# Two table loads, a GpSimd wait, finer kernel sums and a residual add moved within a two-layer vision tower

### What is the reference?

```python
h = h + _L0_attn_ref(_layernorm(h), ...)      # gated rotations, a scan over tokens
h = h + _L0_ffn_ref(_layernorm(h), ...)
#   S = softmax(x @ Wg); G, I = top_k(S^T, k)          8 experts, k = 16 tokens each
#   hmid = gelu(x[I] @ W1 + b1); out = hmid @ W2 + b2
#   new_x = scatter_add(G * out at I)
h = h + _L1_attn_ref(_layernorm(h), ...)
#   V = exp(dt * Lambda * ell); K = einsum('hn,hnl->hl', C * B, V).real
#   y = irfft(rfft(x) * rfft(K)) + x * D
h = h + _L1_ffn_ref(h, ...)                   # 64 experts, two for each token
```

### What was edited?

ScalarE loads the table for logarithms ahead of its last residual copy instead of behind it, and the table for gelu ahead of the gather copies instead of at the first gelu. GpSimd waits for the route (`route0`) before the last three operations on `UU` and the products. After the route TensorE runs one warming product instead of four, and after the experts two fewer. The kernel is summed in eight parts, the last of them during the third normalisation, and its transpose and transform move there too, to another bank. `h1` is added to the scattered result by VectorE as it leaves the PSUM, not by an identity product. The fold of the last column comes behind all four normalisations, and TensorE waits for `ks` at 3 before the first forward product.

```diff
-KSUM = (0, 13, 26, 39, 52, T)
+KSUM = (0, 8, 16, 24, 32, 40, 48, 56, T)
...
             pe.wait_ge(s["xtms"], 4)
             tr(PS[0:T, 4, 0:128], rt0[:, 5, :], ident).then_inc(s["pt_ps"], 1)
-            keep_warm(7, 4)
+            keep_warm(7, 1)
...
-            pe.wait_ge(s["kpads"], 1)
-            tr(PS[0:T, 1, 0:128], kern[:, :], ident).then_inc(s["k_ps"], 1)
-            pe.wait_ge(s["moe_in"], 16 * 2)
-            mm(PS[:, 3, 256:256 + E1], wrT, cbT, start=True, stop=True)
-            pe.wait_ge(s["ks"], 1)
-            mm(PS[:, 3, 0:128], cst[0:T, C_DFT:C_DFT + 128], kT, start=True, stop=True)
-            mm(PS[:, 3, 128:256], cst[0:T, C_DFT + 128:C_DFT + 256], kT, start=True, stop=True)\
-                .then_inc(s["k_ps"], 1)
-            keep_warm(0, 2)
-            pe.wait_ge(s["ybs"], 4)
-
             def behind_choice(g):
 
-                mm(PS[:, g, 0:CT], ident, h1[:, cs(g)], start=True, stop=False, skip_group_check=True)
+                if g < 2:
+                    pe.wait_ge(s["ybs"], g + 1)
+                else:
+                    pe.wait_ge(s["selg"], 4 + g - 1)
                 for b in range(g * CI, g * CI + CI):
-                    last = mm(PS[:, g, tile4(b)], Yb[:, b, :], selG[:, g, tile4(b)], start=False,
-                              stop=b % CI == CI - 1, skip_group_check=True)
+                    last = mm(PS[:, g, tile4(b)], Yb[:, b, :], selG[:, g, tile4(b)], start=True, stop=True)
                 last.then_inc(s["h2_ps"], 1)
 
+            def kernel_rows():
+
+                pe.wait_ge(s["moe_in"], 16 * 2)
+                mm(PS[:, 4, 384:384 + E1], wrT, cbT, start=True, stop=True)
+                pe.wait_ge(s["kpads"], 1)
+                tr(PS[0:T, 4, 0:128], kern[:, :], ident).then_inc(s["k_ps"], 1)
+
+            def kernel_spectrum():
+
+                pe.wait_ge(s["ks"], 1)
+                mm(PS[:, 4, 128:256], cst[0:T, C_DFT:C_DFT + 128], kT, start=True, stop=True)
+                mm(PS[:, 4, 256:384], cst[0:T, C_DFT + 128:C_DFT + 256], kT, start=True, stop=True)\
+                    .then_inc(s["k_ps"], 1)
...
                 if c + 2 < NC:
                     behind_choice(c + 2)
+            pe.wait_ge(s["xnr"], 9)
+            kernel_rows()
             variance(2, NC - 1)
             for c in range(NC):
                 pe.wait_ge(s["xnr"], 8 + c + 1)
                 for b in range(c * CI, c * CI + CI):
                     last = tr(PS[0:T, c, tok4(b)], xn[:, im(b)], ident)
                 last.then_inc(s["xs_ps"], 1)
+                if c == 1:
+                    kernel_spectrum()
...
+            pe.wait_ge(s["ks"], 3)
             forward(0)
...
             nc.scalar.activation(pC, pC, ACT.Sin, scale=-TWO_PI, bias=vec(V_HPI)).then_inc(s["trg"], 1)
+            nc.scalar.preload_act_table_set("natural_log_exp_and_others")
             residual1(NC - 1)
-
-            nc.scalar.preload_act_table_set("natural_log_exp_and_others")
             for c in range(NC):
                 squares(1, c)
...
+            nc.scalar.preload_act_table_set("gelu_and_others")
             for g in range(NC):
                 act.wait_ge(s["ga_ps"], g + 1)
...
-            for g in (0, 2):
+            for g in (0, 1):
                 act.wait_ge(s["yt_ps"], g + 1)
...
+            def kernel_sum(k):
+
+                lo, hi = KSUM[k], KSUM[k + 1]
+                dve.wait_ge(s["prods"], -(-hi // PB))
+                return v.tensor_reduce(kern[:, lo:hi], prod[:, lo:hi, :], AX, ALU.add)
+
             for e in range(E0):
                 outputs(e)
-                if 1 <= e <= 5:
-                    lo, hi = KSUM[e - 1], KSUM[e]
-                    dve.wait_ge(s["prods"], -(-hi // PB))
-                    last = v.tensor_reduce(kern[:, lo:hi], prod[:, lo:hi, :], AX, ALU.add)
-                    if e == 5:
-                        link(last)
-                        v.tensor_tensor(kern[:, 0:1], kern[:, 0:1], col(DD), ALU.add).then_inc(s["kpads"], 1)
-            dve.wait_ge(s["k_ps"], 1)
-            v.tensor_copy(kT, PS[0:T, 1, 0:128]).then_inc(s["ks"], 1)
-            for g in (1, 3):
+                if e < E0 - 1:
+                    kernel_sum(e)
+            for g in (2, 3):
                 dve.wait_ge(s["yt_ps"], g + 1)
                 v.tensor_copy(Yb[:, CI * g:CI * g + CI, :], PS[:, 4 + g, :].rearrange("p (b d) -> p b d", b=CI))\
-                    .then_inc(s["ybs"], 1)
-            dve.wait_ge(s["k_ps"], 2)
-            v.tensor_copy(wc[:, :], PS[:, 3, 256:256 + E1]).then_inc(s["ks"], 1)
-            v.tensor_copy(kf.rearrange("p k d -> p (k d)"), PS[:, 3, 0:256]).then_inc(s["ks"], 1)
-
-            def h2_copy(c):
+                    .then_inc(s["selg"], 1)
+            def h2_sum(c):
                 dve.wait_ge(s["h2_ps"], c + 1)
-                v.tensor_copy(h2[:, cs(c)], PS[:, c, 0:CT]).then_inc(s["h2s"], 1)
-
-            h2_copy(0)
-            h2_copy(1)
-            for c in range(NC):
-                if c + 2 < NC:
-                    h2_copy(c + 2)
-                normalise(2, c)
+                v.tensor_tensor(h2[:, cs(c)], PS[:, c, 0:CT], h1[:, cs(c)], ALU.add).then_inc(s["h2s"], 1)
+
+            def fold_last_column(c):
+
                 dve.wait_ge(s["xnr"], 8 + c + 1)
                 ends = [z[:, c * CT + T - 1:(c + 1) * CT:T] for z in (xn, h2)]
                 v.scalar_tensor_tensor(ends[1], ends[0], kern[:, 0:1], ends[1], ALU.mult, ALU.add).then_inc(s["h2f"], 1)
+
+            h2_sum(0)
+            h2_sum(1)
+            for c in range(NC):
+                if c + 2 < NC:
+                    h2_sum(c + 2)
+                if c == 2:
+                    link(kernel_sum(E0 - 1))
+                    v.tensor_tensor(kern[:, 0:1], kern[:, 0:1], col(DD), ALU.add).then_inc(s["kpads"], 1)
+                if c == 3:
+                    dve.wait_ge(s["k_ps"], 1)
+                    v.tensor_copy(kT, PS[0:T, 4, 0:128]).then_inc(s["ks"], 1)
+                normalise(2, c)
+
+            for c in range(NC):
+                fold_last_column(c)
+            dve.wait_ge(s["k_ps"], 2)
+            v.tensor_copy(kf.rearrange("p k d -> p (k d)"), PS[:, 4, 128:384]).then_inc(s["ks"], 1)
+            v.tensor_copy(wc[:, :], PS[:, 4, 384:384 + E1]).then_inc(s["ks"], 1)
...
             link(p.tensor_tensor(UU[:, :, 0, :], t0, t1, ALU.subtract))
+            pool.wait_ge(s["route0"], 1)
             p.tensor_tensor(t0, va[1], fac(10), ALU.mult)
```

More of the change, by code:

```diff
@@ L544, in _, with image_rows @@
             pe.wait_ge(s["ffn0_in"], 32)
+            def image_rows(c):
+                for b in range(c * CI, c * CI + CI):
+                    last = tr(PS[0:T, c, tok4(b)], xn[:, im(b)], ident)
+                last.then_inc(s["xtm_ps"], 1)
             for c in range(NC):
@@ L550, in _ @@
                     last.then_inc(s["lg0_ps"], 1)
[L551 to L555, removed]
+                else:
+                    image_rows(c)
+            image_rows(NC - 1)
             pe.wait_ge(s["sms"], 1)
```

### What does the profiler show before the change?

The page is one execution under the profiler, slowest core; times in us unless marked ns, Lnnn a source line. Parts: engine busy times, 40 slices in busy tenths (PEclk is TensorE's granted clock), DMA queues, the critical chain, the costliest instruction groups (busy, mean ns, idle before and its releaser), DMA issues.

```text
span 299.1 us, 5551 instructions
## 1 busy us (share of the span) xinstructions
PE 259.8 (87%) x1677; PEld 221.2 (74%) x1679; DVE 179.0 (60%) x474; ACT 128.5 (43%) x325; POOL 131.7 (44%) x146
## 2 busy tenths in 40 slices
PE   8939958673998999997878899999999999895985
PEld 8927636462987885465557799999999999883874
DVE  2598699248759535799798366844433334148930
ACT  4053845760355154253214534444455544403652
POOL 0471011799992000029218677665555555601200
PEclk9997968997799999998958699999999999997899
DMA  7920000000000000002466848889899894050000
GB/s 269 418 78 1 0 1 0 0 2 0 0 0 2 0 0 2 1 1 71 142 227 197 291 152 294 287 286 310 291 310 320 307 299 146 20 142 5 18 28 29
DMA packets 17503, 37.01 MB, mean 124 GB/s; under 512 B 2879, under 2 KB 9414, under 8 KB 17226
## 3 DMA queue, kind: packets, MB, share of 16 engines
q1 hardware_dynamic: 13706, 32.99, 32.6%
q0 software_dynamic: 2080, 2.15, 2.4%
q10 hardware_dynamic: 1696, 1.61, 1.6%
HBM read 34.06 MB, written 4.74 MB: 130 GB/s over the span
## 4 chain that ended last, share of the span: by engine, by line
PE 58%; DVE 22%; DMA 8%; ACT 6%; issue 4%; POOL 1%; ACTq 0%; DVEq 0%; POOLq 0%
PE PS L771 15%; PE PS L778 14%; PE PS L859 3%; PE PS L455 3%; PE PS L867 3%; DMA ssm<-in_ssm 3%; DMA R<-moe_rows,tabd 3%; DVE kern L1316 2%; PE PS L645 1%; PE PS L483 1%; PE PS L566 1%; PE PS L657 1%; PE PS L652 1%; DMA moe_out_rows<-R,ixs 1%; PE PS L659 1%
## 5 line engine op out<-in xcount | busy, mean ns | idle before, releaser
L1514 DVE TENSOR_TENSOR R<-PS,b1blk 128x512 f32<-128x512 f32 x48 | 33.2, 691 | 43.1 <-PE PS L771 43.1
L771 PE MATMUL PS<-R 128*128 x384 | 52.8, 282 | 1.8 <-DVE R L1508 1.3
L778 PE MATMUL PS<-R 128*128 128x128 f32 x384 | 50.9, 276 | 0.6 <-ACT R L1079 0.6
L1079 ACT ACTIVATE R<-R 128x512 f32<-128x512 f32 x48 | 30.2, 629 | 49.0 <-DVE R L1514 49.0
L771 PEld LDWEIGHTS PS<-R 128*128 128x128 f32 x384 | 48.4, 198 | 2.3 <-issue 2.2
L778 PEld LDWEIGHTS PS<-R 128*128 128x128 f32 x384 | 47.0, 193 | 0.8 <-ACT R L1079 0.8
L1743 POOL DMA_INDIRECT moe_out_rows<-R,ixs x32 | 31.4, 980 | 25.6 <-ACT R L1075 24.6
L1738 POOL DMA_INDIRECT R<-moe_rows,tabd x17 | 19.7, 1157 | 18.2 <-DVE tabd L1496 11.9
L455 PE MATMUL PS<-cst 128*128 128x256 f32 x94 | 25.9, 419 | 0.0
L455 PEld LDWEIGHTS PS<-cst 128*128 128x128 f32 x94 | 19.1, 211 | 3.0 <-issue 0.4
L1710 POOL TENSOR_TENSOR R<-R 128x1024 f32<-128x1024 f32 x8 | 20.6, 2615 | 0.1
(11 more groups left out here) (350 smaller groups left out, 537.9 us busy)
## 6 DMA issues: line engine op xcount, KB each, us to landing
R<-in_experts_w SPq DMA_DIRECT2D x48, 512.0 KB, 4.7
R<-in_L_ffn_W SPq DMA_DIRECT2D x2, 1024.0 KB, 11.4
R<-in_patches SPq DMA_DIRECT2D x2, 512.0 KB, 6.1
cst<-in_constants SPq DMA_DIRECT2D x1, 725.0 KB, 8.4
moe_rows<-R SPq DMA_DIRECT2D x1, 520.0 KB
residual_rows<-R SPq DMA_DIRECT2D x1, 520.0 KB
R<-in_tok_weights ACTq DMA_DIRECT2D x1, 512.0 KB, 4.1
RF<-in_L_ffn_Wf SPq DMA_DIRECT2D x2, 256.0 KB, 3.2
```

The source lines that it names most:

```text
L771: last = mm(PS[:, j % RING, c * CAP:(c + 1) * CAP], ring[j][:, c * 128:(c + 1) * 128], xTs[:, bass.ds(begin, CAP)], start=True, stop=True)
L778: last = mm(PS[:, 4 + j % RING, 128:256], hs[:, j % RING, c * CAP:(c + 1) * CAP], ring[j][:, F1 + c * D:F1 + (c + 1) * D], start=c == 0, s ...
L1079: nc.scalar.activation(hs[:, j % RING, :], hpre[:, j % RING, :], ACT.Silu).then_inc(s["hss"], 1)
L1514: v.tensor_tensor(hpre[:, j % RING, :].rearrange("p (c q) -> p c q", c=4), PS[:, j % RING, :].rearrange("p (c q) -> p c q", c=4), bias, AL ...
```

### How fast was the old version?

| what | value |
| --- | --- |
| time, median of 3 runs | 298.77 us (298.46 to 305.21) |
| the profiled execution: its own time | 300.96 us |
| its span in the profile | 299.1 us |
| busy share: TensorE, VectorE, ScalarE, GpSimd | 87%, 60%, 43%, 44% |
| chain that ended last, by engine | PE 58%, DVE 22%, DMA 8%, ACT 6%, issue 4% |
| granted TensorE clock, mean | 0.926 of full speed |
| GpSimd busy, in 7.5 us slices from 52 us on | 7, 9, 9, 9, 9, 2 tenths |
| granted clock in 65 to 73, 73 to 81, 81 to 97 us | 0.87, 0.70, 1.00 |

### What was expected?

From 56 to 114 us engines hand work to each other one after another, so each link's length counts. Savings of 1.3 + 4.1 + 1.0 + 0.7 + 1.9 + 1.3 - 2.3 = 8.0 us give 290.8 us, range 287.5 to 295.

### What happened to the run time?

The edit saved 2.9% of the run time.

The changed kernel takes 291.39 us (median of 4, 288.68 to 295.23), the kernel before 298.62 us (median of 4) beside it: ratio 0.971, 95% interval 0.966 to 0.977. The slowest run on either side, 295.23 and 305.21 us, was disturbed and is not in the ratio. The profiled execution took 290.76 us, with a span of 288.9 us.

What follows compares the result with a forecast made beforehand.

Steps and rivals of the forecast that it cites:

- The first table load hides: Between last residual copy and second normalisation's squares: ScalarE's load, moved into idle time ahead of that copy, saves 1.3 us.
- The second table load: At the first gelu: the load hides too, but the first expert's product ends almost with it, so nothing counted.
- The routing without GpSimd's contention: Last three routing steps, 68.2 to 73.1 us: with GpSimd held until the route stands, some 0.8 us needed, 4.1 won.
- Five of eight warming products gone: Ahead of the gather: eight took 3.42 us; without five, VectorE's selection sets the pace, about 1 us more won.
- The rival: TensorE, idle about 3 us before the selection weights, loses its clock through sixteen expert groups: some 7 us returned, 298 us.
- Kernel sums in parts that fit under an expert: Among the experts: parts of an estimated 1.1 us fit under a pace of about 1.75; net 0.7 us won.
- The transform, two warming products and identity products leave the way: Before the third normalisation: transform and two warming products save 1.9 us; three identity products of 0.44 save 1.3.
- 2.3 us are given back: Last sum and kernel's turn precede the last variance; first forward product waits for two copies: estimated 2.3 us lost.
- The rest shifts along: Behind the changed part: the remainder only moves earlier, so the 8.0 us sum gives 290.8 us.

### Why the prediction came out right, and where its steps were off

The forecast was 290.8 us, by a sum of 8.0 us; 291.39 us were measured, 7.2 us less than before. Followed to the first forward product of the convolution, and counted from a mark that the change leaves alone (GpSimd's first product for `UU`), the two traces give 6.4 us of the sum: 52.40 us before, 46.01 after.

**The main cause.** GpSimd now waits until the route stands, so that VectorE's three last routing steps take 0.20, 0.29 and 0.23 us and not 0.94, 1.54 and 2.32; and the kernel sums, in eight parts, take GpSimd's products as they come, so that the experts are not held back by the delay that the wait causes. In these runs neither gave the gain without the other. Without the wait, all else as changed, the kernel took 297.5 us, ratio to before 1.001 (0.992 to 1.010), and the forward product came 4.1 us later, 3.1 of them the route's. The wait put alone into the kernel before left it at 300.2 us, 1.006 (0.998 to 1.013). With both table loads, the wait and the fewer warming products, but five sums, it was 298.9 us, 1.000 (0.989 to 1.011). That one with the sums in eight parts took 294.8 us, 0.985 (0.981 to 0.990). That is about half of the whole gain of 2.9%; in its trace it is 6.0 of the 6.4 us, though 1.7 of them come from a clock that fell at other moments. The rest of the change (the transform, the two warming products and the identity products) shows in the traces as 1.8 us: from the last expert's output to the first forward product it took 16.34 us in that kernel and 14.59 in the changed one. The parts that lie behind the route alone (the eight sums, the transform and the identity products, without the wait and with all the warming products) were not run.

**Step by step.**

- *The first table load hides: 1.3 us.* Right. The softmax's first step came 2.49 us behind the mark before and 1.06 after: 1.4 us. The second table load was counted at nothing: before, it ended at 82.97 us and the first expert's product at 82.95; no run moves it alone.
- *The routing without GpSimd's contention: 4.1 us.* Right: the route stands 5.54 us sooner, 1.43 of them the table load's. The Trainium skill, page "SBUF — State Buffer", section "Who interferes with whom", says that a VectorE instruction with two SBUF inputs contends with a GpSimd instruction that reads SBUF, and that the order of issue decides which of them is blocked. This trace agrees: before, the last step, which multiplies two operands in SBUF, began at 70.78 us, 0.11 us behind the start of GpSimd's first product for the kernel sums, took 2.32 and ended 0.09 us behind that product. The two steps ahead of it too ended 0.05 and 0.15 us behind a product of GpSimd's that had begun before them.
- *Five of eight warming products gone, since the selection then sets the pace: about 1 us won.* Wrong in the changed kernel's trace, and this is the step that failed there. (The edit takes out six of the eight.) From the route to the first gelu it took 9.89 us before and 10.77 after: 0.9 us lost. VectorE's selection did not set the pace. The granted clock was one half from 70 to 80 us, the gather took 6.03 us, and the selection weights were ready 1.97 us before the gather was done. With all eight put back (four calls), all else as changed, the clock stayed whole there, the same way took 7.64 us, and the forward product came 2.0 us sooner than in the changed kernel (288.99 us in whole time, ratio 0.967, 0.960 to 0.974, which overlaps the changed kernel's). Over four runs of each the mean granted clock of the whole kernel was 0.924 to 0.958 as changed and 0.947 to 0.969 with the four calls. I had counted the warming products as a delay only, and left out what the clock may take back. How much it takes differs between executions: in the kernel before with both table loads moved, the wait, the fewer warming products and eight sums, which is the changed program as far as the experts, the clock fell at other moments, the gather took 3.89 us, and the way took 9.11 us; there TensorE did wait 1.41 us for the selection weights, whose operation took 3.46 us beside GpSimd:

```profile
68.57 3.89 PE L566 MATMUL PS<-R 65*128 65x128 f32 x32
73.86 1.22 PE L573 MATMUL PS<-cst,R 65*128 65x65 f32 x16 [1.41 <-DVE R L1300]
```

  That is 0.8 us less than before, near what the step counted, and still 1.5 more than with all eight warming products.
- *The rival: TensorE idles for the selection weights and loses its clock through the experts, 298 us.* Half right. The clock fell, but the idle stretches that came before the fall, 1.48 and 0.97 us, lay ahead of the turns of the softmax and of the route, not ahead of the weights, and the clock was whole again by 80 us. Its price was too low: two of the experts' sixteen groups of products, at half the clock, took 3.52 us, where one takes 0.86 at the full clock; for sixteen that would make some 14 us and not 7.
- *Kernel sums in parts that fit under an expert: 0.7 us net.* Right in size, partly by luck: from the first gelu to the last output it took 15.78 us before and 15.13 after. GpSimd's products, expected about 1 us later, began 3.5 us later and ended 1.4 us later, counted from the mark; no sum waited for them, with the first gelu as late as it came. With all the warming products behind the route put back the first gelu came 3.1 us sooner, the sums waited for GpSimd, and the same stretch took 16.82 us. The step was priced against the kernel before; beside the wait the parts are worth more: 2.2 us between the same two points, 17.66 us with five sums and 15.44 with eight.
- *The transform, two warming products and identity products leave the way, 3.2 us; 2.3 us are given back.* Right: the forward product follows the last output 14.59 us later, after 15.67 before, 1.1 us won where 0.9 were counted. Its parts: from the turn of the experts' results to the second chunk's normalisation 12.55 us before and 8.68 after, 3.9 won; from there to the forward product 3.06 and 5.19, 2.1 given back. A loss of 0.7 that I had not seen lies ahead of both: the four warming calls behind the experts, which ended together with the last output before, now end after it.
- *The rest shifts along.* Not shown. Behind the first forward product the profiled execution took 184.66 us before and 181.17 after, 3.5 us less in a part that the change does not touch; over eight kernels with the same program there it ran from 179.5 to 187.0 us. Part of it may be the clock: in that stretch the granted clock was at one half for 27.3 us before and 17.8 after, and the three longest of the eight are the three with most of it (23.9 to 27.3 us); but the one with least, 10.4 us, took 182.5. What set that stretch stays open, and with it why the whole time fell by more than the 6.4 us that the steps explain. The four traces that came to the forward product soonest have four of its five shortest values; I have no experiment on it.

The right number thus rests on four right steps, one wrong one of 1.9 us (1.0 won against 0.9 lost), and 0.8 us (7.2 less 6.4) from outside the steps. That the sum came within 0.6 us of the measured time is in part luck: the unexplained 0.8 us made good some of what the wrong step lost, and both are small beside the 7.5 us by which the stretch behind moves.

### What carries over to other kernels?

Where two engines feed one stage, letting one go first only moves the wait to what the other produces: look up what consumes the delayed engine's work, and cut that into parts no larger than what arrives at a time, so that an engine that works in order never stands at a part that is not there yet. Before you take out a product that only keeps TensorE warm, price the work behind it at both levels of its clock. And if a part of the program that you didn't touch varies by more than the effect, compare traces at landmarks ahead of it.

### What did the runs show of the hardware that I had not expected?

The contention between VectorE and GpSimd goes either way, decided by 0.1 us. In the changed kernel VectorE's weighting of the selection began at 70.17 us and took 2.29 us, while GpSimd's product, begun 0.06 us later, took 3.50 (VectorE's and GpSimd's timelines):

```profile
70.17 2.29 DVE L1313 TENSOR_TENSOR R<-R,sm 65x2048 f32<-65x2048 f32 x1
```

```profile
70.23 3.50 POOL L1729 TENSOR_TENSOR R<-R 128x576 f32<-128x576 f32 x1
```

In the kernel before with both table loads moved, the wait, the fewer warming products and eight sums, GpSimd's product began first and took 1.40 us, and VectorE's step, begun 0.08 us later, took 3.46:

```profile
70.34 3.46 DVE L1300 TENSOR_TENSOR R<-R,sm 65x2048 f32<-65x2048 f32 x1
```

```profile
70.26 1.40 POOL L1705 TENSOR_TENSOR R<-R 128x576 f32<-128x576 f32 x1
```

The loser waits for nearly the whole of the other's instruction. The kernel sums, reductions of one SBUF operand, show nothing of it: 1.21 us each, beside GpSimd's products, in both kernels.

The granted clock also differed between kernels whose program is the same as far as the experts. In that last kernel with the old five sums it was at one half from 70.2 to 80.4 us; with its eight sums it was so from 65.3 to 68.7 and again from 75.5 to 78.9 us. By the times this decided the contention above too: at half the clock the turn of the route took TensorE 0.47 us, against 0.32 at the full clock with five sums, so that VectorE's weighting came 3.08 us behind the route and not 2.93, while GpSimd's product came 3.0 us behind it in both. One profile of each kernel cannot say how often either comes, so the 2.0 us by which the forward product came sooner with all the warming products are those of these traces.
